# A Mamba block with a table-weight FFN: epsilon and the sign of the mean move from VectorE to ScalarE

**Trace summary.** How to read it: one execution, slowest core, us unless ns; L and a number is a source line. 1 busy time by engine, 2 the same in 40 slices (tenths; PEclk the granted TensorE clock), 3 DMA queues, 4 the chain that set the end, 5 groups by cost and what they waited for, 6 DMA issues and landing times.

```text
span 2410.1 us, 33907 instructions
## 1 busy us (share of the span) xinstructions
PE 2180.3 (90%) x11323; PEld 1586.7 (66%) x11352; DVE 2209.5 (92%) x1783; ACT 1641.0 (68%) x4349; POOL 1792.9 (74%) x1631
## 2 busy tenths in 40 slices
PE   7999999557998989898989898989898989898999
PEld 3667767445757576767676766666666667676756
DVE  6899898999999999999999999999999999999930
ACT  3778877656767676767676767676777777676722
POOL 0122210778899998999999989899999999999932
PEclk9999999557999999999999999999999999999999
DMA  4334335221222121212131313131313131313000
GB/s 151 109 112 142 103 107 186 87 77 56 84 61 90 52 92 49 93 53 95 46 105 36 106 36 105 36 105 36 108 33 118 35 107 40 101 40 105 18 14 13
DMA packets 90452, 189.15 MB, mean 78 GB/s; under 512 B 12206, under 2 KB 45614, under 8 KB 90278
## 3 DMA queue, kind: packets, MB, share of 16 engines
q1 hardware_dynamic: 76454, 153.44, 19.3%
q0 software_dynamic: 9216, 25.17, 4.5%
q10 hardware_dynamic: 4608, 8.39, 0.9%
HBM read 143.47 MB, written 43.50 MB: 78 GB/s over the span
## 4 chain that ended last, share of the span: by engine, by line
DVE 47%; issue 19%; PE 16%; POOL 13%; ACT 3%; DMA 2%; DVEq 0%; POOLq 0%; SPq 0%; ACTq 0%
DVE psum L1321 35%; POOL work L691 9%; DVE work L1334 6%; PE psum L773 4%; PE psum L869 3%; PE psum L887 2%; PE psum L881 2%; DVE work L1253 1%; DMA work<-token_r,work 1%; DVE work L1244 1%; PE psum L909 1%; POOL work L672 1%; PE psum L800 1%; PE psum L790 1%; POOL work L675 1%
## 5 line engine op out<-in xcount | busy, mean ns | idle before, releaser
L691 POOL TENSOR_TENSOR work<-work 128x1024 f32<-128x1024 f32 x512 | 1227.1, 2401 | 66.6 <-DVE psum L1321 36.2
L1321 DVE TENSOR_TENSOR_SCAN psum<-psum,work 128x1024 f32<-128x1024 f32 x512 | 1171.6, 2288 | 0.0
L1148 ACT ACTIVATE psum<-work,small 128x255 f32<-128x255 f32 x2048 | 845.9, 458 | 0.0
L909 PE MATMUL psum<-ident,work 128*128 128x128 f32 x4096 | 598.1, 294 | 196.3 <-DVE work L1334 195.9
L909 PEld LDWEIGHTS psum<-ident,work 128*128 128x128 f32 x4096 | 500.0, 151 | 381.6 <-DVE work L1334 230.9
L1334 DVE TENSOR_TENSOR work<-psum,work 128x1024 f32<-128x1024 f32 x512 | 625.3, 1221 | 43.4 <-DVE psum L1321 1.9
L881 PE MATMUL psum<-work,ffw 128*128 128x256 f32 x2816 | 651.0, 380 | 0.8 <-ACT work L1093 0.8
L881 PEld LDWEIGHTS psum<-work,ffw 128*128 128x128 f32 x2816 | 517.0, 190 | 67.4 <-issue 6.7
L1064 ACT ACTIVATE small<-psum 128x4 f32<-128x4 f32 x448 | 77.2, 172 | 445.1 <-DVE work L1334 444.0
L887 PE MATMUL psum<-ffw,work 128*128 128x512 f32 x704 | 323.4, 593 | 0.0
L869 PE MATMUL psum<-outw,work 128*128 128x512 f32 x512 | 250.6, 626 | 0.0
(11 more groups left out here) (108 smaller groups left out, 1573.6 us busy)
## 6 DMA issues: line engine op xcount, KB each, us to landing
work<-bc SPq DMA_DIRECT2D x128, 512.0 KB, 4.4
work<-chan SPq DMA_DIRECT2D x64, 512.0 KB, 3.4
chan<-work SPq DMA_DIRECT2D x32, 512.0 KB, 4.6
chan<-work SPq DMA_DIRECT2D x16, 1024.0 KB, 7.6
work<-widx SPq DMA_DIRECT2D x16, 512.0 KB, 4.8
out<-work ACTq DMA_DIRECT2D x32, 256.0 KB, 2.0
ffw<-in_wT SPq DMA_DIRECT2D x2, 2048.0 KB, 11.0
work<-ids_a SPq DMA_DIRECT2D x8, 256.0 KB, 3.6
```

Of the source, the lines that this page charges most:

```text
L691: ins = nc.gpsimd.tensor_tensor(dbu[at % ND], dtu[pair % 2][:, e % 2, :].rearrange("p (a t) -> p a t", a=1).broadcast_to([P, QN, TB]), b_r ...
L909: mm = nc.tensor.matmul(p_yt[:, e % 2, b2, :], hc[at % NG][:, i, P * b2:P * b2 + P], ident[:], is_transpose=True, start=(q % QP == 0 and i ...
L1148: nc.scalar.activation(hq[at % 2][:, i, 1:TB], tiles[pair % 2][:, e % 2, 0, 1:TB], ACT.Exp, scale=a_neg[:, n:n + 1]).then_inc(da_ready, 1)
L1321: nc.vector.tensor_tensor_scan(h, h, dbu[at % ND].rearrange("p i t -> p (i t)"), 0.0, ALU.mult, ALU.add).then_inc(scanned, 1)
```

**Old kernel.**

| | before |
|---|---|
| time, median of 3 (lowest to highest) | 2410.33 us (2409.25 to 2410.66) |
| profiled execution: its time / its span | 2411.94 us / 2410.1 us |
| busy, share of the span: TensorE | 2180.3 us, 90% |
| VectorE | 2209.5 us, 92% |
| ScalarE | 1641.0 us, 68% |
| GpSimd | 1792.9 us, 74% |
| VectorE and GpSimd busy in the 500 us from 1500 us | 486.6 and 459.7 us |
| granted TensorE clock, mean, share of full speed | 0.943 |

**Computes.**

```python
h = softmax(table, axis=1)[x]                    # x: (2, 2048) ids, table (168, 512)
h = h + mamba(layernorm(h))                      # RMS norm, in_proj, conv, silu, selective scan, out_proj
h = h + ffn(layernorm(h))

def layernorm(x, eps=1e-05):
    m, v = mean(x), var(x)                       # over the 512 features
    return (x - m) / sqrt(v + eps)

def scan_step(h, dt, B, C, u):                   # h: (1024, 16)
    h = exp(dt * A) * h + (dt * u) * B
    return h, sum(h * C, axis=-1) + D * u

def ffn(x):                                      # weights lut[idx], 16 values; 512 -> 1376 -> 512
    return (silu(x @ lut[gate_idx].T) * (x @ lut[up_idx].T)) @ lut[down_idx].T
```

**Change tried.**

`bn_stats` writes to a buffer of its own for each of the two token tiles of a chunk. The two one-column operations behind `bn_aggr`, variance plus epsilon and mean times -1, leave VectorE and become two ScalarE activations in a new step `eps`, planned at slot s+7, ahead of which ScalarE issues that slot's exponentials. `rstd` on GpSimd waits for both of them. VectorE waits, before `bn_stats`, for the aggregation of the same tile one chunk earlier.

```diff
             dve.put(s + 5, "stats", c, n)
             pool.put(s + 8, "rstd", c, n)
+            act.put(s + 7, "eps", c, n)
             act.put(s + 8, "norm", c, n)
...
-        ln = ra.cut([6])
+        lns = [ra.cut([6]) for _ in range(TBB)]
...
             def rstd(c, tb):
-                pool.wait_ge(stats_ready, TBB * c + tb + 1)
+                pool.wait_ge(eps_added, 2 * (TBB * c + tb + 1))
...
             def step(name, c, n):
-                if name == "h2":
+                if name == "eps":
+                    act.wait_ge(stats_ready, TBB * c + n + 1)
+                    nc.scalar.activation(moments[n][:, 1:2], moments[n][:, 1:2], ACT.Copy, bias=EPS).then_inc(eps_added, 1)
+                    nc.scalar.activation(moments[n][:, 0:1], moments[n][:, 0:1], ACT.Copy, scale=-1.0
+                                         ).then_inc(eps_added, 1)
+                elif name == "h2":
...
                     dve.wait_ge(h2_ready[n], 16 * (c + 1))
-                    nc.vector.bn_stats(ln[:, 0:6], h2[c % 2][:, n, :]).then_inc(bn_part, 1)
+                    if c > 0:
+                        dve.wait_ge(stats_ready, TBB * (c - 1) + n + 1)
+                    nc.vector.bn_stats(lns[n], h2[c % 2][:, n, :]).then_inc(bn_part, 1)
 
                     dve.wait_ge(bn_part, TBB * c + n + 1)
-                    nc.vector.bn_aggr(moments[n][:, 0:2], ln[:, 0:6]).then_inc(var_ready, 1)
-                    dve.wait_ge(var_ready, TBB * c + n + 1)
-                    nc.vector.tensor_scalar(moments[n][:, 1:2], moments[n][:, 1:2], EPS, None, ALU.add
-                                            ).then_inc(stats_part, 1)
-                    nc.vector.tensor_scalar(moments[n][:, 0:1], moments[n][:, 0:1], -1.0, None, ALU.mult
-                                            ).then_inc(stats_ready, 1)
+                    nc.vector.bn_aggr(moments[n][:, 0:2], lns[n]).then_inc(stats_ready, 1)
```

More of the change, by code:

```diff
@@ L419, in lm_tower_kernel @@
         h2_ready = [sem(f"h2_with_residual{tb}") for tb in range(TBB)]
-        stats_part = sem("ln_stats_part")
         stats_ready = sem("ln_stats_ready")
         bn_part = sem("ln_bn_stats_ready")
-        var_ready = sem("ln_variance_ready")
+        eps_added = sem("ln_epsilon_added")
         rstd_part = sem("ln_rstd_part")
```

**Effect.** New time over old: 0.9974, so close to no change.

| | before | after |
|---|---|---|
| time, median of 20 runs (lowest to highest) | 2410.49 us (2408.76 to 2412.48) | 2404.56 us (2399.83 to 2406.57) |
| ratio to before, with 95% interval | | 0.9974 (0.9968 to 0.9980) |
| profiled execution: its time / its span | 2411.94 / 2410.1 us | 2404.48 / 2402.7 us |
| VectorE busy | 2209.5 us | 2202.4 us |
| ScalarE busy | 1641.0 us | 1648.6 us |

The kernel is faster by 5.9 us, 0.26%. The prediction said 2403.2 us.

The account below looks back on a forecast made before the run. VectorE was taken to set the pace in the second stage, from about 560 to 2335 us. 30 x 0.25 = 7.5 us saved, about 0.1 us lost in the last two steps; predicted 2403.2 us, range 2400.0 to 2409.5.

Parts of the forecast that it names:

- 0.25 us per tile: VectorE's stats steps: without the two operations the product starts about 0.10 us behind the aggregation's start, not 0.35.
- a wait for the aggregation's result and the issue of two operations: VectorE, aggregation's start to product's start: 0.35 us, of which 0.22 waiting for the result and 0.13 issuing the two operations.
- the sum: Second stage on VectorE: some 30 of 32 stats steps lie under the scan, so 30 x 0.25 = 7.5 us saved.
- GpSimd's later start: GpSimd's power waits for ScalarE and starts up to 2 us late, but catches up before its busy FFN phase.
- The feared loss: GpSimd's busy phase: scan input ready only 1.4 us ahead; lateness not made up loses up to 1 us per chunk.
- that way, about 2418 us: GpSimd's delay not made up: 16 chunks each give back 0.5 us, lose up to 1 more; slower by over 0.2%: 0.09.
- The tail: Last two stats steps, behind the last scan: about 0.1 us longer for the hop to ScalarE.

**Why the prediction was right.**

The measured change is -5.9 us to a median of 2404.56 us (ratio 0.9974, 0.9968 to 0.9980); forecast were -7.1 us and 2403.2 us, in a range of 2400.0 to 2409.5.

**Main cause: VectorE's own stream got 0.26 us shorter per token tile.** A slot is one scan and one product with C on VectorE, and the scan never finds its inputs missing. With the two one-column operations gone, the product with C starts 0.09 us behind the start of the aggregation instead of 0.35 us, and the slot takes 4.12 us instead of 4.38 us. The prediction had 0.25 us per tile and 30 tiles. The 30 slots with moments in them lost 7.3 us in the trace. Leaving both operations out altogether gave 2404.69 us, a ratio of 0.9979 (0.9970 to 0.9988), which can't be told from that of moving them, and the scans took the same 1868.95 us from first to last. Adding only the ScalarE steps and GpSimd's wait for them to the kernel before gave a ratio of 1.0004 (0.9995 to 1.0013), and so did the buffers alone; the scans took 0.1 and 0.3 us longer. So neither the destination nor the buffers had a part in the gain that can be seen.

**What the 0.26 us were made of.** The prediction split them by the rows into a wait for the aggregation's result and the issue of two operations. With both kept on VectorE but issued behind the product, the slot took 4.24 us: 0.14 us were the wait and 0.12 us the issue. That kernel was 2.6 us faster than the kernel before (ratio 0.9988, 0.9979 to 0.9997), so about half of the gain per slot was to be had without moving work off VectorE. Two such operations last 0.14 to 0.15 us each in the trace, but start 0.06 to 0.07 us apart. The Trainium skill, Perfetto Trace Analysis, section Optimizing Scalar/DVE Operations, states an overhead of about 60 ns for a VectorE operation on SBUF, with a profiled latency of about twice that since half of it overlaps with the next; the trace agrees, with 0.06 to 0.07 us from start to start and 0.14 to 0.15 us for one.

**The step that was mis-sized: the sum, 7.5 us under the scans and about 7 in all; 5.75 us were measured from first to last scan.** It counted the saving per tile as if all of it would reach the end, since VectorE was taken to set the pace in the whole stage. The 30 slots with moments gave 7.3 us; the first tile's gave 3.5 instead of 3.9, the second tile's the full 3.9. The slots without moments took 1.6 us back. Counted by slots, 1.4 of these are stalls of 0.36 us between a scan and its product, of which there were eight instead of four.

Whether they cost the whole that much is not shown. With waits that are already met put ahead of the moments there were four stalls again, but the added waits themselves put 2.0 us behind the landing of the residual's DMA, and the scans took 1869.09 us, as with eight stalls. Four of the eight also lie ahead of a point where VectorE waits anyway and could absorb them: in 12 of 15 chunks the first tile's moments start only when the residual's DMA has landed, and GpSimd, which issues it, has worked up to then for 77.1 to 77.3 us in nine chunks without waiting for another engine. In that stretch it is GpSimd and its DMA, and not VectorE, that set the pace. The forecast of 7.1 us is also 0.3 us less than its own terms give, 7.5 less 0.1, with no term for the rest.

**GpSimd's later start was read from an exception.** The prediction had GpSimd's power, the first step of (v+eps)^-0.5, start up to 2 us late. In the tile it looked at, GpSimd does wait 1.34 us for ScalarE, and the power starts 1.45 us later against the aggregation. But in 24 of 30 tiles GpSimd had come to the power only 3.8 to 4.4 us behind the aggregation anyway; the median moved by 0.12 us. That this would cost nothing was right. The feared loss, the slack of the scan's input used up, didn't come: the smallest slack in a chunk, from the end of GpSimd's input to the start of the scan that takes it, was 0.8 to 1.4 us in 13 of 16 chunks before and 0.7 to 1.4 us after. The time given for that way, about 2418 us, counts half of its loss of "up to 1 us more" per chunk: with no saving and 1 us lost in each of 16 chunks it would be 2426 us.

**The tail was wrong in size, without effect.** The prediction had the last two steps, behind the last scan, get 0.1 us longer. The last tile's power starts 8 us later against the aggregation than before (0.5 to 8.5 us), since ScalarE's list has another copy, which waits for TensorE, ahead of the new step. From the waits and the timeline of the changed kernel:

```profile
POOL small L623 <- ACT small L1083: 22.6, 5, 11.7
```

```profile
2335.36 0.60 PE L873 MATMUL psum<-ident,work 128*128 128x128 f32 x4
2335.80 5.32 PE L887 MATMUL psum<-ffw,work 128*128 128x512 f32 x12
2336.00 0.60 ACT L1098 ACTIVATE work<-psum 128x512 f32<-128x512 f32 x1 [10.03 <-PE psum L873]
2336.49 0.19 ACT L1082 ACTIVATE small<-small 128x1 f32<-128x1 f32 x1
...
2337.71 0.81 ACT L1094 ACTIVATE work<-work,small 128x512 f32<-128x512 f32 x1 [0.93 <-POOL small L626]
...
2340.95 0.60 PE L873 MATMUL psum<-ident,work 128*128 128x128 f32 x4
```

TensorE is in the down projection (L887) until 2341.12 and takes the normalized tile (L873) only then, 5.59 us behind the one before it, exactly as before the change (2342.81 to 2348.40). From the last scan's start to the end the changed kernel took 103.75 us, the kernel before 104.72 us, within what traces of this kernel differ by anyway (102.3 to 104.7 us in seven).

**What to carry to other kernels.**

On an engine that sets the pace, price a short operation by the step from start to start, and add the wait for its input when it follows its producer at once: here two operations of 0.15 us cost 0.12 us of issue and 0.14 us of waiting. Moving such a pair behind the next independent instruction already takes the wait away. Before summing savings over all tiles, look for the point in each round at which the engine waits for another queue: what is saved shortly ahead of it may be given back there, while work put behind it is paid in full in that stretch, as two waits already met were, with 0.17 us in each of 12 chunks. And take the handoff's price from all tiles, not from one.

**What the runs showed of the hardware.**

VectorE has rare stalls of 0.36 us that follow its list of instructions and not what the other engines do: in four kernels with 3218 VectorE records, waits included, they were in slots 18, 132, 243 and 412; in the two with 3184 they were in the same eight slots of each, with 3248 in six. Counting the records shows the pattern. In all seven traces together, each of the 38 stalls stands at record 62 of a block of 128 (records 958, 1470, 1982 and 2750 in the kernel before). That place comes up 18 times under the scans, and a stall shows only where it falls between a scan and the wait ahead of its product, with nothing else running on VectorE. Behind each of the 38, a packet of 8192 bytes on the queue that the profile calls q14 instruction started 0.6 to 1.9 us after the product's start; one did so in 144 of the 2692 other slots that hold a scan and a product alone. So the stalls go with the loading of VectorE's instructions, and adding or removing instructions moves them. What in the loading holds VectorE up isn't shown.

The gather that adds the residual (128 rows of 512 float32, 262,144 bytes) takes 4.9 us from GpSimd's issue to landing, the median of 32. The Trainium skill, DMA: Bandwidth & Descriptors, section Anatomy of one DMA, gives for a DMA issued by GpSimd 2.0 us plus its bytes over 436e3 per us. By that it would take an estimated 2.6 us; here the measurement decides.

Single profiles of this kernel differ for reasons of their own: the first scan started between 429.18 and 431.12 us in the seven traces, and the stretch from the last scan's start to the end took 102.3 to 104.7 us. Differences of 1 or 2 us were therefore read slot by slot, not from the spans.
